# An attention and low-rank feed-forward layer on eight cores: a third filling bank, key sums split between VectorE and GpSimd, and reciprocals as powers

### What does this kernel compute?

```python
def reference(x, qkv_w, qkv_b, out_w, out_b, U1, V1, b1, U2, V2, b2):   # x: (4, 4096, 1024) f32
    q, k, v = heads(einsum('btc,oc->bto', x, qkv_w) + qkv_b)            # 16 heads of 64
    att = softmax(where(causal, einsum('bhqd,bhkd->bhqk', q, k) / 8, -inf))
    a = einsum('btc,oc->bto', merge(einsum('bhqk,bhkd->bhqd', att, v)), out_w) + out_b
    x = layernorm(x + a)
    P = einsum('bsd,dr->bsr', x, U1)                 # rank 256
    H = gelu(einsum('bsr,rf->bsf', P, V1) + b1)      # 4096 wide
    return layernorm(x + einsum('bsr,rd->bsd', einsum('bsf,fr->bsr', H, U2), V2) + b2)
```

### What does the change do?

- The filling work has three banks instead of two. The third is the second of the two O banks; all units now use the first O. ScalarE copies O to `t32` as soon as a unit's last product with the values is in (`oc`), and the next unit's first product waits for this copy.
- The key additions are an item of their own (`s`), put half way through the next group's filling work instead of right behind the subtraction.
- Of the full key groups, those with an odd number except the last are added by GpSimd into `tot` (`pool_s`), the others by VectorE into `wsum`; before the diagonal part VectorE adds both halves of `wsum` to `tot`.
- ScalarE copies the filled bank with the sums to `s32`; GpSimd raises it to the power -1 and multiplies `t32` by it.

```diff
@@ -13,6 +13,7 @@
 DM, T, OWN, DFF, RANK = 1024, 4096, 2048, 4096, 256
 KV_SLOTS, Q_SLOTS, STG, OST = 6, 3, 3, 4
 PIECES = 4
+NF = 3
 
 
 class WorkOrder:
@@ -36,16 +38,19 @@
         self.first.append(len(self.groups))
         self.slots = [(u, b) for u, (R, g, p) in enumerate(self.units) for b in range(g + 1)]
         self.slot0 = {u: s for s, (u, b) in reversed(list(enumerate(self.slots)))}
-        self.sums, n = [], 0
+        self.sums, self.psums, n, m = [], [], 0, 0
         for u, i in self.groups:
             g = self.units[u][1]
             if i >= 4 * g:
                 n += 1 if g == 0 and i == 0 else 2
+            elif self.pooled(u, i):
+                m += 1 if i == 1 else 2
             elif i > 0:
                 n += 1
             if g > 0 and i == 4 * g - 1:
-                n += 1
+                n += 2
             self.sums.append(n)
+            self.psums.append(m)
         self.kv_next = self.q_next = 0
         self.kv_free = KV_SLOTS
         self.q_free = Q_SLOTS
@@ -55,6 +60,10 @@
         self.chunk_last = {}
         self.build()
         self.n_banks = self.banks
+
+    def pooled(self, u, i):
+
+        return i % 2 == 1 and i < 4 * self.units[u][1] - 1
 
 
     def put(self, *item):
@@ -129,7 +138,7 @@
 
     def open(self, key):
         b = self.banks
-        while b >= 2 and b - 2 not in self.closed:
+        while b >= NF and b - NF not in self.closed:
             self.run(self.later.pop(0)[1])
         self.bank[key] = b
         self.banks += 1
@@ -294,21 +303,34 @@
             if i == 4 * g + 3:
                 self.q_free = max(self.q_free, u + 1 + Q_SLOTS)
             upto = len(rest) * (n + 1) // len(gs)
-            for f in rest[done:upto]:
+            for k, f in enumerate(rest[done:upto]):
+                if k == (upto - done) // 2:
+                    self.sum_up()
                 f()
                 self.step()
+            self.sum_up()
             done = upto
             self.put("p", G)
-            if i == 4 * g + 3:
-                self.put("n1", u)
+            self.summed = G
             if G > 0:
                 self.value(G - 1)
             self.step()
         if stage == 7:
+            self.sum_up()
             self.value(gs[-1])
         for f in end:
             f()
             self.step()
+
+    def sum_up(self):
+
+        if self.summed is None:
+            return
+        self.put("s", self.summed)
+        u, i = self.groups[self.summed]
+        if i == 4 * self.units[u][1] + 3:
+            self.put("n1", u)
+        self.summed = None
 
     def value(self, G):
         self.put("pv", G)
@@ -318,6 +340,7 @@
             self.kv_free = max(self.kv_free, self.slot0[u] + i // 4 + 1 + KV_SLOTS)
             self.loads()
         if i == 4 * g + 3:
+            self.put("oc", u)
             self.after(1, "n2", u)
 
     def build(self):
@@ -439,8 +462,9 @@
         self.tot = [t.bitcast(F32).rearrange("p (h q) -> p h q", h=2) for t in self.totb]
         self.toth = [t.rearrange("p (h q two) -> p h q two", h=2, two=2)[:, :, :, 1] for t in self.totb]
         self.totl = [al(f"totl{i}", [128, 2, 512], BF16) for i in range(2)]
-        self.r32 = al("r32", [128, 512])
+        self.s32 = al("s32", [128, 512])
         self.t32 = al("t32", [128, 512])
+        self.neg1 = al("neg1", [128, 512])
         self.atst = [al(f"atst{i}", [128, 2, 512], BF16) for i in range(2)]
         self.arA = al("arA", [128, 92 * KB], BF16)
         self.arB = al("arB", [128, 78 * KB], BF16)
@@ -483,11 +507,11 @@
 
         self.S = [self.nc.alloc_psum_tensor(f"S{i}", [128, 2, 512], F32).ap() for i in range(2)]
         self.O = [self.nc.alloc_psum_tensor(f"O{i}", [128, 512], F32).ap() for i in range(2)]
-        self.F = [self.nc.alloc_psum_tensor(f"F{i}", [128, 512], F32).ap() for i in range(2)]
+        self.F = [self.nc.alloc_psum_tensor(f"F{i}", [128, 512], F32).ap() for i in range(2)] + self.O[1:]
...
         self.s = {}
...
@@ -513,7 +537,7 @@
         for it in w.items:
             if it[0] == "mm" and it[2] == PIECES - 1 or it[0] in ("bnd", "bd1", "n2", "tr"):
                 self.tno[it[1]] = len(self.tno) + 1
-            if it[0] in ("lo", "bmx", "bd2", "n3", "res", "tl"):
+            if it[0] in ("lo", "bmx", "bd2", "res", "tl"):
                 self.gno[it[1]] = len(self.gno) + 1
         self.pl_no, n = [], 0
         for u, i in w.groups:
@@ -560,7 +584,7 @@
         return self.nc
 
     def fbank(self, key):
-        return self.F[(self.bno[key] - 1) % 2]
+        return self.F[(self.bno[key] - 1) % NF]
 
     def split_io(self, n):
 
@@ -761,8 +785,12 @@
 
     def pe_give(self, e, key):
 
-        if self.bno[key] > 2:
-            e.wait_ge(self.s["v_bank"], self.gno[self.at_bank[self.bno[key] - 2]])
+        if self.bno[key] > NF:
+            old = self.at_bank[self.bno[key] - NF]
+            if old in self.gno:
+                e.wait_ge(self.s["v_bank"], self.gno[old])
+            else:
+                e.wait_ge(self.s["a_n3"], old + 1)
 
     def pe_fill(self, e, key, k):
         w, s = self.w, self.s
@@ -842,8 +870,8 @@
         u, i = w.groups[G]
         g = w.units[u][1]
         e.wait_ge(s["v_pl"], self.pl_no[G])
-        if i == 0 and u >= 2:
-            e.wait_ge(s["v_t32"], u - 1)
+        if i == 0 and u >= 1:
+            e.wait_ge(s["a_oc"], u)
         for par in range(2):
             cc = 2 * i + par
             slot = w.slot0[u] + cc // 8
@@ -852,14 +880,14 @@
             ph, pl = self.ph[G % 2][:, par], self.pl[G % 2][:, par]
             for a, b in ((0, ph), (1, ph), (0, pl)):
                 for h in range(2):
-                    last = e.matmul(self.O[u % 2][64 * h:64 * h + 64, q0:512], vt[:, a, 64 * h:64 * h + 64],
+                    last = e.matmul(self.O[0][64 * h:64 * h + 64, q0:512], vt[:, a, 64 * h:64 * h + 64],
                                     b[:, h, q0:512], start=(cc == 0 and a == 0 and b is ph),
                                     stop=(cc == 8 * g + 7 and b is pl))
         last.then_inc(s["t_pv"], 1)
 
     def pe_ffn(self, e):
         w, s = self.w, self.s
-        e.wait_ge(s["v_bank"], w.n_banks)
+        e.wait_ge(s["v_bank"], len(self.gno))
         for m in range(128):
             self.pe_h(e, m)
             if m > 0:
@@ -925,9 +953,21 @@
                 self.act_ev(e, k)
             elif kind == "qk":
                 self.act_exp(e, k)
+            elif kind == "oc":
+                e.wait_ge(s["t_pv"], w.first[k + 1])
+                if k > 0:
+                    e.wait_ge(s["v_n5"], k)
+                e.activation(out=self.t32, in_=self.O[0], func=AF.Copy, bias=0.0,
+                             scale=1.0).then_inc(s["a_oc"], 1)
+            elif kind == "n3":
+                e.wait_ge(s["t_bank"], self.tno[k])
+                if k > 0:
+                    e.wait_ge(s["g_div"], k)
+                e.activation(out=self.s32, in_=self.fbank(k), func=AF.Copy, bias=0.0,
+                             scale=1.0).then_inc(s["a_n3"], 1)
             elif kind == "n4":
                 p = w.units[k][2]
-                e.wait_ge(s["v_t32"], k + 1)
+                e.wait_ge(s["g_div"], k + 1)
                 if k >= 2:
                     e.wait_ge(s["c_at"][k % 2], 16 * (k // 2))
                 e.activation(out=self.atst[k % 2][:, 0], in_=self.t32, func=AF.Identity,
@@ -1010,7 +1050,9 @@
             e.wait_ge(s["v_bank"], self.gno["bd", R, g])
         if G >= 2:
             e.wait_ge(s["v_pl"], self.pl_no[G - 2])
-            if w.sums[G - 2]:
+            if w.pooled(*w.groups[G - 2]):
+                e.wait_ge(s["g_sum"], w.psums[G - 2])
+            elif w.sums[G - 2]:
                 e.wait_ge(s["v_sum"], w.sums[G - 2])
         for par in range(2):
             q0 = 64 * max(0, 2 * i + par - 8 * g)
@@ -1045,6 +1087,7 @@
         w, s = self.w, self.s
         self.me = 0
         e.memset(self.ones, 1.0).then_inc(s["v_const"], 1)
+        e.memset(self.neg1, -1.0).then_inc(s["v_const"], 1)
         e.memset(self.pc[:, 0:1], 0.5).then_inc(s["v_const"], 1)
         e.memset(self.pc[:, 1:2], -0.5).then_inc(s["v_const"], 1)
         self.step(e, e.memset(self.qsel, 0.0))
@@ -1063,20 +1106,12 @@
                 self.dve_lo(e, k)
             elif kind == "p":
                 self.dve_p(e, k)
+            elif kind == "s":
+                self.dve_s(e, k)
             elif kind == "n1":
                 e.wait_ge(s["v_sum"], self.n_sum)
                 e.tensor_tensor(self.totl[k % 2], self.tot[k % 2], self.toth[k % 2],
                                 ALU.subtract).then_inc(s["v_tl"], 1)
-            elif kind == "n3":
-                e.wait_ge(s["t_bank"], self.tno[k])
-                if k > 0:
-                    e.wait_ge(s["v_t32"], k)
-                e.reciprocal(self.r32, self.fbank(k)).then_inc(s["v_bank"], 1)
-                e.wait_ge(s["t_pv"], w.first[k + 1])
-                e.wait_ge(s["v_bank"], self.gno[k])
```

(60 more changed lines are left out.)

### Where does the old version spend its time?

One profiled execution on the slowest core, in us unless ns is written; L12 is line 12 of the kernel. 1 busy time (PEld: TensorE's weight loads), 2 busy tenths in 40 slices (PEclk: granted clock), 3 DMA queues, 4 the chain that ended last, 5 costly groups with the idle time before them and its releaser, 6 DMA issues.

```text
span 2863.1 us, 40620 instructions; the slowest of 8 cores (2838.7 to 2863.1 us)
## 1 busy us (share of the span) xinstructions
PE 2368.3 (83%) x14832; PEld 1008.6 (35%) x15080; DVE 1851.7 (65%) x1709; ACT 1031.6 (36%) x1262; POOL 125.2 (4%) x108
## 2 busy tenths in 40 slices
PE   3788889977987888978999888868787767999996
PEld 1333333423432333333333333323333333444442
DVE  2334668877896899845578688879878844233343
ACT  2332344444544445332344444433333322222221
POOL 0000000000000000000000000010100111010111
PEclk8898989988998999999999999989998988999998
DMA  7563373254324231142531422153221144010111
GB/s 204 165 196 117 104 239 92 82 179 134 113 73 170 73 104 54 51 148 78 181 111 38 158 77 84 41 183 93 85 78 49 38 135 119 1 39 21 60 59 44
DMA packets 214753, 291.13 MB, mean 102 GB/s; under 512 B 108448, under 2 KB 154656, under 8 KB 211488
## 3 DMA queue, kind: packets, MB, share of 16 engines
q1 hardware_dynamic: 214560, 288.52, 31.8%
HBM read 196.21 MB, written 92.27 MB: 101 GB/s over the span
## 4 chain that ended last, share of the span: by engine, by line
PE 51%; DVE 19%; issue 14%; DMA 7%; ACT 6%; POOL 2%; SPq 1%; DVEq 0%; ACTq 0%; POOLq 0%
PE F L718 9%; PE F L719 9%; PE F L717 8%; PE O L855 8%; PE S L831 6%; DVE wsum L1150 5%; DVE arB L1161 3%; DVE r L1074 3%; ACT arB L1034 3%; PE S L719 2%; PE S L717 2%; PE S L718 2%; DMA stg<-qkv_wT 2%; DMA stg<-x_fullT 2%; DMA arA<-x_scr 2%
## 5 line engine op out<-in xcount | busy, mean ns | idle before, releaser
L1034 ACT ACTIVATE arB<-S,mneg 128x1024 f32<-128x1024 f32 (+6 forms) x640 | 586.3, 963 | 825.0 <-PE S L831 470.3
L718 PE MATMUL F<-arA 128*128 128x512 bf16 x1566 | 624.2, 399 | 137.0 <-DVE arA L1117 60.9
L717 PE MATMUL F<-arA 128*128 128x512 bf16 x1432 | 569.5, 398 | 172.8 <-DVE arA L1143 109.8
L719 PE MATMUL F<-arA 128*128 128x512 bf16 x1589 | 631.5, 397 | 2.0 <-issue 0.2
L1161 DVE TENSOR_TENSOR arB<-arB 128x2048 bf16<-128x2048 f32 x192 | 440.8, 2297 | 158.4 <-ACT arB L1034 158.3
L855 PE MATMUL O<-arB 128*64 128x512 bf16 (+7 forms) x3840 | 436.2, 363 | 27.6 <-DVE arB L1161 21.3
L831 PE MATMUL S<-arB 64*128 64x512 bf16 (+7 forms) x3840 | 419.1, 350 | 20.4 <-DMA arB<-vs_scr 12.1
L1150 DVE TENSOR_TENSOR wsum<-wsum,arB 128x2048 f32<-128x2048 f32 x168 | 383.9, 2285 | 0.0
L717 PEld LDWEIGHTS F<-arA 128*128 128x128 bf16 x1600 | 160.6, 100 | 550.6 <-issue 408.2
L855 PEld LDWEIGHTS O<-arB 128*64 128x64 bf16 x3840 | 189.3, 112 | 282.1 <-issue 187.3
L831 PEld LDWEIGHTS S<-arB 64*128 64x128 bf16 x3840 | 151.7, 96 | 265.1 <-issue 161.6
(11 more groups left out here) (79 smaller groups left out, 1551.2 us busy)
## 6 DMA issues: line engine op xcount, KB each, us to landing
arB<-ks_scr SPq DMA_DIRECT2D x80, 512.0 KB, 4.1
arB<-vs_scr SPq DMA_DIRECT2D x80, 512.0 KB, 5.1
xs_scr<-arA SPq DMA_DIRECT2D x12, 2048.0 KB, 12.8
arA<-xs_scr SPq DMA_DIRECT2D x12, 2048.0 KB, 9.6
stg<-x_fullT SPq DMA_DIRECT2D x32, 512.0 KB, 6.2
ks_scr<-arA SPq DMA_DIRECT2D x64, 256.0 KB, 2.5
vs_scr<-arA SPq DMA_DIRECT2D x64, 256.0 KB, 3.1
stg<-qkv_wT SPq DMA_DIRECT2D x24, 512.0 KB, 5.9
```

The source lines that it names most:

```text
L717: e.matmul(out, lh, rh, start=start, stop=False)
L718: e.matmul(out, lh, rl, start=False, stop=False)
L719: return e.matmul(out, ll, rh, start=False, stop=stop)
L1034: e.activation(out=self.p32[G % 2][:, par, :, q0:512], in_=self.S[par][:, :, q0:512], func=AF.Exp, bias=self.mneg[:, u:u + 1], scale=0.125 ...
```

### How long did it take before?

| | |
|---|---|
| time of the kernel, two runs | 2857.72 and 3118.0 us |
| profiled execution | 2864.63 us, span 2863.1 us on its slowest core |
| the other cores' spans | 2838.7 to 2859.3 us, granted clock 0.93 to 0.94 |
| TensorE matmul busy | 2368.3 us (83%) |
| VectorE busy | 1851.7 us (65%) |
| ScalarE busy | 1031.6 us (36%) |
| GpSimd busy | 125.2 us (4%) |
| chain that ended last | TensorE 51%, VectorE 19%, issue 14%, DMA 7%, ScalarE 6%, GpSimd 2% |

### What happened to the run time?

Change in run time: +83.5%.

| | kernel before | kernel after |
|---|---|---|
| lowest time, and median of all 10 and 12 runs | 2855.6 us, 2864.8 us | 5243.2 us, 5319.0 us |
| ratio | 1 | 1.8355 (95% interval 1.8309 to 1.8400) |
| profiled span | 2863.1 us | 5314.7 us |
| TensorE busy, mean granted clock | 2368.3 us, 0.93 | 2500.1 us, 0.72 |
| VectorE busy | 1851.7 us | 1805.9 us |

The account below looks back on a forecast made before the run. The prediction took TensorE to set the pace, held up by VectorE where filling matmuls wait for banks. From 2858 us it took 130 us of bank waits and added 40 us for the power: 2768 us, range 2680 to 3130.

Parts of the forecast that it names:

- The price of the power: GpSimd's power on 512 columns: no row had it; up to 8 us taken for the forecast, 20 us or more on the other side.
- the open term: The time of GpSimd's power on 512 columns, known only for one column, at 2.40 us, most of it waiting for VectorE.
- the case of up to 8 us: GpSimd's power takes up to 8 us, ScalarE's in-order copy behind it costs little, and the kernel takes 2768 us.
- worst case: Power of 20 us or more: ScalarE stands some 12 us in each of 32 units, VectorE is shut out, 3112 us.
- the sum: Whole kernel: 2858 - 130 + 40 = 2768 us, with 130 us for bank waits saved and 40 us added.
- some 1 us a unit: Cost of ScalarE's in-order copy standing behind GpSimd's power, if the power takes up to 8 us.
- What a long power does: At 20 us or more, ScalarE stands some 12 us before its next exponentials in each of 32 units: 3112 us.
- VectorE shut out of SBUF during the power: While GpSimd runs a power of 20 us or more, VectorE is shut out; no separate size given.
- The additions exclude each other: GpSimd's 120 additions: 276 us of exclusion replace 165 us of VectorE's work, so the pair's load hardly falls.
- 265 us of work less for VectorE: VectorE loses key additions (165 us), reciprocals (107 us) and products (22 us), and gets back half-size additions (29 us).
- Third bank and postponed additions, 100 to 150 us: TensorE's filling matmuls: one more bank and evictions let past the additions remove 100 to 150 us of bank waits.
- the two leading waits for evictions: TensorE's filling matmuls waiting for VectorE's subtractions to free their banks: 171 us together before the change.

### Why was the prediction wrong?

The prediction was 2768 us, a gain of some 3%, with a range of 2680 to 3130 us; the kernel took 5243.2 us at its fastest, 1.8355 (1.8309 to 1.8400) of the kernel before.

**The main cause is the length of one operation.** GpSimd takes 83.2 us to raise 128x512 float32 values to the power -1; VectorE's reciprocal took 3.35 us. ScalarE's queue has the copy of the divided result only two steps of the work order after the power, so it stands there before its next exponentials, 2619.7 us over the 32 units, and TensorE has soon nothing to do. With a multiplication in place of the power, and nothing else changed, the kernel took 2728.4 us, 0.954 (0.9517 to 0.9563) of the kernel before. With the power on 128 of 512 columns (21.9 us) it took 3281.4 us. Between that and the full power each further microsecond of the power cost 1.0 us a unit.

Step by step:

- **The price of the power: wrong, and this step failed the prediction.** It named the power as the open term, for which no row had 512 columns, and then took the case of up to 8 us as the likeliest; its worst case was "20 us or more", priced at 20 us. Neither came from a row, and the sum put 40 us in for the likeliest case where its "some 1 us a unit" gives 32. A row of one column could not settle it: 0.57 us undisturbed is a small price if the columns overlap, and 512 times as much, 290 us, if they don't. The open term thus reached from a few us to 290 us a unit, an estimate from that one row, and the range should have gone far above 3130 us. The measured price is 83.23 / 512 = 0.163 us a column.
- **What a long power does: right in kind, too small in size.** The worst case was a power of 20 us, of which 12 us were to be a stop of ScalarE in each unit, 3112 us in all. With the power on 128 columns ScalarE stood 658.5 us over the 32 units, 20.6 us in each, and this 21.9 us power cost (3281.4 - 2728.4) / 32 = 17.3 us a unit over the multiplication. ScalarE's lead is short, as the copy follows two steps behind.
- **VectorE shut out of SBUF during the power: wrong.** VectorE's subtraction and addition inside an 83.8 us power took 2.29 and 2.28 us. The Trainium skill ("SBUF — State Buffer", the section on the two separate sides) says of a VectorE operation with two SBUF inputs and a GpSimd operation that whichever starts first holds the shared ports for its whole length. The trace does not agree for the power, which held up neither of the two. It does agree the other way round: a power that starts while VectorE is in such an operation waits for it. In the kernel before, the power of one column that took 2.40 us and not 0.57 us began at 1915.67, 0.31 us into this VectorE subtraction:

```profile
1915.36 2.29 DVE L1161 TENSOR_TENSOR arB<-arB 128x2048 bf16<-128x2048 f32 x1
```

  As the prediction said, most of those 2.40 us were a wait for VectorE. With the full power, all key sums on VectorE, and neither ScalarE nor VectorE waiting for the divided result, GpSimd was in powers for 2652.9 of 4013.7 us, and VectorE's large subtraction took 2.32 us on the mean, over 192 of them.
- **The additions exclude each other, so sharing them gives no capacity: right, and it goes further than the prediction said.** GpSimd's addition of 128x1024, 2.34 us undisturbed, took 3.72 us on the mean with the multiplication in place, and VectorE's 2.29 us subtraction 2.98 us. With all sums back on VectorE the kernel took 2633.8 us in one run, 0.916 of the kernel before: the shared sums cost some 110 us. The prediction said that the load on the two engines together hardly falls, and put no loss into its sum. It counted 265 us of work less for VectorE; with the multiplication in place VectorE was busy for 1820.8 us, only 31 us less than before the change.
- **Third bank and postponed additions, 100 to 150 us: right in kind, too small.** With the multiplication the two leading waits for evictions fell from 109.8 and 60.9 us to 9.9 and 13.2 us, and TensorE's waits for evictions over all banks from 295.2 to 46.2 us. The kernel fell by 2860.1 - 2728.4 = 131.7 us, close to the 130 us of the sum, but by luck, since two errors offset each other there: with the sums back on VectorE the kernel took 2633.8 us where the kernel before, run beside it, took 2877.0 us, a gain of 243 us, and the shared sums took some 110 us of it away. With the sums shared, there is no gain without the third bank: with two banks the kernel took 2910.6 and 2930.6 us, 1.015 of the kernel before against 0.954 with three, some 175 us.

How much of the gain is owed to the reciprocal's absence from VectorE (107 us busy), to the postponed additions or to the third bank without shared sums was not measured, each by itself. Nor was a kernel with everything but the power that still computes the reciprocal, which a correct one needs somewhere.

Putting the power off ScalarE's path would not have saved the change. With ScalarE's copy and VectorE's split reading a constant tile, so that neither waited for the division, the kernel still took 5083.2 us, since GpSimd's own key sums stood behind the power and ScalarE waited 1956.6 us for them. With those on VectorE as well it still took 4015.2 us, since the small powers of the score bounds stood behind the large ones and VectorE waited 922.7 us for them. And the powers alone are 2663 us of GpSimd, nearly the 2863 us span of the kernel before.

### What carries over to other kernels?

An operation that the profile shows on one column only has no price for a wide tile: bound it by columns times that row, and widen the range to there, or measure it alone first. Before work moves to an idle engine, list everything that comes behind it in that engine's queue and in the queues of those that read its result; here that was the next exponentials, the key sums, the score bounds and the row norms. And an idle GpSimd isn't free capacity for float32 additions from SBUF beside a VectorE that does the same: with 72 large additions less and 24 half-size ones more, VectorE was busy for 54 us more (1820.8 against 1767.2 us).

### What did the runs show of the hardware?

- The power on GpSimd is a rate, not a fixed cost: 0.57 us for one column undisturbed, 21.9 us for 128 and 83.2 us for 512 columns of 128 partitions.
- VectorE's two-input operations run at full speed inside a GpSimd power (2.29 and 2.28 us), and only a power's start waits for the one that VectorE is in (83.78 against 82.14 us). Why the power lets VectorE in is not shown. GpSimd's and VectorE's additions hold each other up. In the kernel after, the first of these lines is GpSimd's, two additions that take 4.7 us undisturbed; the others are VectorE's, and their 2.29 us become 3.56 and 4.44 us (timeline):

```profile
1924.87 8.77 POOL L1342 TENSOR_TENSOR tot<-tot,arB 128x1024 f32<-128x1024 f32 x2 [2.47 <-ACT arB L1076]
...
1927.87 3.56 DVE L1195 TENSOR_TENSOR arB<-arB 128x2048 bf16<-128x2048 f32 x1 [0.80 <-ACT arB L1076]
1931.35 4.44 DVE L1185 TENSOR_TENSOR wsum<-wsum,arB 128x2048 f32<-128x2048 f32 x1
```

- TensorE's granted clock was lower where it worked less: 0.93 of full speed in the kernel before from 200 to 2300 us, where it was busy for 84%, and 0.70 in the kernel after from 200 to 4700 us, where it was busy for 40%. The lower clock added nothing that can be seen: from 21.9 to 83.2 us of power the mean clock fell from 0.88 to 0.74, and the kernel grew by just the power's length.
